# The distances stage as straight programs with one load queue and early first keys; the router's logit copies one turn later

## What was changed

In `distances`, VectorE, ScalarE, GpSimd and SyncE get programs written out for all 16 passes, with no loops; TensorE keeps one loop of 128 rounds of four tiles. The clears at the start of the stage are gone but for one column, and so are the fake first copies that they served, and GpSimd's small gate instruction. ScalarE's rows are loaded in five parts of three, not four of four, and by SyncE. The keys of the first four tiles are loaded first and by themselves, and the rest of the keys after all rows. GpSimd's rows come in two parts, the first while its last tile is still running. VectorE's last step of a tile's chain has its own semaphore, so TensorE waits for that. In `route`, the logits of pair k-2, not k-1, are copied in turn k.

```diff
+    PARTS = [(n, n + 3) for n in range(0, N_SCALAR, 3)]
+    P_PARTS = [(0, 3), (3, N_POOL)]
...
 @block.sync
+            load_keys(0, 0, early=True)
+            for part in range(2):
+                load_front(part, 0)
+            for part in range(len(PARTS)):
+                load_scalar(part, 0)
+            for part in range(2):
+                load_back(part, 0)
+            load_keys(0, 0, first=EARLY)
+            load_keys(0, 1)
+            for h in range(PASSES):
+                for t in range(TILES):
+                    if h + 1 < PASSES:
+                        last = TILES - 1
+                        if t == last - 3:
+                            sp.wait_ge(chain, CHAIN * h + N_FRONT + STEPS * (last - 1) + 2 * SOME - 1)
+                            load_front(0, h + 1)
+                            sp.wait_ge(chain, CHAIN * h + N_FRONT + STEPS * last)
+                            load_front(1, h + 1)
+                        if t == last - 2:
+                            sp.wait_ge(chain, CHAIN * h + N_FRONT + STEPS * last + SOME)
+                            load_back(0, h + 1)
+                            sp.wait_ge(acc_done, TILES * (h + 1))
+                            load_back(1, h + 1)
+                        if t == last:
+                            for part, (first, end) in enumerate(PARTS):
+                                sp.wait_ge(abs_done, N_SCALAR * (TILES * h + last) + end)
+                                load_scalar(part, h + 1)
+                    leave(TILES * h + t)
...
 @block.gpsimd
-                pool.wait_ge(p_turned, TILES * h + t + 1)
-                pool.tensor_tensor(gate[:, :], gate[:, :], gate[:, :], ALU.add)
+                if g >= RING:
+                    pool.wait_ge(p_turned, g - RING + 1)
...
+                    if t == TILES - 1 and h + 1 < PASSES:
+                        for part, (_, end) in enumerate(P_PARTS):
+                            if n == end - 2:
+                                pool.wait_ge(max_done, maxes + end - 1)
+                                load_rows(part, h + 1)
...
 @block.tensor
-            with pe.Fori(0, 2 * HELD) as h:
-                with pe.Fori(0, LOOP - 1) as j:
-                    for u in range(RING):
-                        tile(h, j, u)
+            with pe.Fori(0, ALL // RING) as j:
                 for u in range(RING):
-                    tile(h, LOOP - 1, u)
+                    tile(j, u)
...
 @block.scalar
-            def load_part(n, i, half):
-                first, end = PARTS[n]
-                act.dma_start(aq_sb[:, first:end, :], rows_of(SCALAR_AT[half] + first, end - first, i)
-                              ).then_inc(aq_in[n], 16)
...
 @block.vector
-            dve.memset(gate[:, :], 0.0)
-            dve.memset(acc[:, :, :], 0.0)
-            dve.memset(d_sb[:, 1:RING, :, :], 0.0)
-            dve.memset(d_ps[:, :, :], 0.0).then_inc(preset, 1)
+            dve.sem_inc(d_copied, 2)
+            dve.memset(acc[:, :, 0:1], 0.0).then_inc(preset, 1)
...
 def route(nc, t1, attended, routerT, ident, base, uT, weights):
-                if k:
-                    take_logits(k - 1)
+                if k >= 2:
+                    take_logits(k - 2)
                 make_base(k)
+            take_logits(NP - 2)
             take_logits(NP - 1)
```

More of the change, by code:

```diff
@@ L1574, in distances @@
     PERIOD = N_FRONT + N_BACK
-    CHAIN = TILES * PERIOD
-    CHAIN0 = PERIOD
+    STEPS = PERIOD - 1
+    CHAIN = TILES * STEPS
+    PASSES = 2 * HELD
+    ALL = PASSES * TILES
+    EARLY = 4
     assert N_FRONT == N_BACK and RING * N_SCALAR % TURN == 0
-    PARTS = [(0, 4), (4, 8), (8, 12), (12, N_SCALAR)]
+    PARTS = [(n, n + 3) for n in range(0, N_SCALAR, 3)]
     SOME = N_FRONT // 2
+    P_PARTS = [(0, 3), (3, N_POOL)]
     with ExitStack() as ctx:
@@ L1606, in distances @@
         less_in = a.sem("less_in")
+        early_in = a.sem("early_in")
         preset = a.sem("preset")
@@ L1610, in distances @@
         chain = a.sem("chain")
+        acc_done = a.sem("acc_done")
         abs_done = a.sem("abs_done")
@@ L1617, in distances, with rows_of @@
         back_in = [a.sem(f"back_in{u}") for u in range(RING)]
-        EMPTY = LEAD + 1
-        TURNED0 = EMPTY * N_SCALAR
         block = a.block()
         ks_tiles = ks.rearrange("(t p) m -> p t m", p=P)
-        def rows_of(first, count, i):
-            return rows2[first:first + count, bass.ds(i * QW, QW)].partition_broadcast(P)
+        def rows_of(first, count, h):
+            i = h // 2
+            return rows2[first:first + count, i * QW:(i + 1) * QW].partition_broadcast(P)
         @block.sync
@@ L1645, in load_front @@
[L1645 to L1667, removed]
@@ L1669, in half_tiles @@
-            def half_tiles(i, half, after):
-                h = 2 * i + half
-                with sp.Fori(0, LOOP - 1) as j:
-                    for u in range(RING):
[L1673 to L1710, removed]
@@ L1711, in _, with load_keys @@
-            for u in range(RING):
-                sp.wait_ge(stored[u], 16 * (2 * HELD * LOOP + 1))
+            def load_keys(batch, half, first=0, early=False):
+                tiles = slice(first, EARLY if early else TILES)
+                for sb, at, count, ready in ((dks_sb[:, half, :, :], FRONT_AT[half], PERIOD, dks_in[half]),
+                                             (aks_sb[:, half, :, :], E + SCALAR_AT[half], N_SCALAR, aks_in[half]),
+                                             (less_sb, 2 * E, 2, less_in)):
+                    if half == 0 or ready is not less_in:
+                        sp.dma_start(sb[:, tiles, :], ks_tiles[:, batch * TILES + tiles.start:batch * TILES + tiles.stop,
+                                                               at:at + count]
+                                     ).then_inc(early_in if early else ready, 16)
@@ new lines, in load_front, with load_back, load_scalar @@
+            def load_front(part, h):
+                n = SOME * part
+                sp.dma_start(fq_sb[:, n:n + SOME, :], rows_of(FRONT_AT[h % 2] + n, SOME, h)).then_inc(fq_in[part], 16)
+            def load_back(part, h):
+                n = SOME * part
+                sp.dma_start(bq_sb[:, n:n + SOME, :], rows_of(BACK_AT[h % 2] + n, SOME, h)).then_inc(bq_in[part], 16)
+            def load_scalar(part, h):
+                first, end = PARTS[part]
+                sp.dma_start(aq_sb[:, first:end, :], rows_of(SCALAR_AT[h % 2] + first, end - first, h)
+                             ).then_inc(aq_in[part], 16)
@@ new lines, in place, with leave @@
+            def place(g):
+                i, t = g // (2 * TILES), g % TILES
+                return out_tiles[:, i * QT:(i + 1) * QT, t * P:(t + 1) * P]
+            def leave(g):
+                u = g % RING
+                sp.wait_ge(d_copied, 2 + g + 1)
+                sp.dma_start(place(g), d_sb[:, u, :, :]).then_inc(stored[u], 16)
+                if g + 3 < ALL and (g + 3) // TILES % 2:
+                    b = (g + 3) % RING
+                    if g:
+                        sp.wait_ge(stored[b], 16 * ((g - 1) // RING + 1))
+                    sp.dma_start(d_sb[:, b, :, :], place(g + 3)).then_inc(back_in[b], 16)
@@ new lines, in _ @@
+            load_keys(0, 0, early=True)
[26 more added lines that the diff above has]
+                    leave(TILES * h + t)
+                batch = 2 * h // PASSES
+                if h % 2 == 0 and batch < (2 * h + 4) // PASSES < B:
+                    load_keys(batch + 1, 0)
+                if h % 2 and batch < (2 * h + 2) // PASSES < B:
+                    load_keys(batch + 1, 1)
@@ L1721, in load_keys, with load_rows, tile @@
                                                          POOL_AT[0]:POOL_AT[0] + 2 * N_POOL]).then_inc(pks_in, 16)
-            def load_rows(i, half):
-                pool.dma_start(pq_sb[:, :, :], rows_of(POOL_AT[half], N_POOL, i)).then_inc(pq_in, 16)
-            def tile(h, half, batch, t):
+            def load_rows(part, h):
+                first, end = P_PARTS[part]
+                pool.dma_start(pq_sb[:, first:end, :], rows_of(POOL_AT[h % 2] + first, end - first, h)
+                               ).then_inc(pq_in[part], 16)
+            def tile(h, t):
+                g = TILES * h + t
                 u = t % RING
-                sums = 1 + N_POOL * (TILES * h + t)
-                maxes = (N_POOL - 1) * (TILES * h + t)
+                half = h % 2
+                sums = N_POOL * g
+                maxes = (N_POOL - 1) * g
                 k2 = [pks_sb[:, t, half * N_POOL + n:half * N_POOL + n + 1] for n in range(N_POOL)]
                 def larger(n, to):
+                    if t == 0:
+                        for part, (first, _) in enumerate(P_PARTS):
+                            if n == first:
+                                pool.wait_ge(pq_in[part], 16 * (h + 1))
                     return pool.tensor_scalar(to, pq_sb[:, n, :], BIG, k2[n], ALU.min, ALU.max)
@@ L1739, in add @@
```

(181 more changed lines are left out.)

25 lines of the change are left out of this document (2 added, 23 removed).

## The program it belongs to

```python
def _l1(q, k, v):
    d = jnp.sum(jnp.abs(q[:, :, None, :] - k[:, None, :, :]), axis=-1)   # 64 rows e, 4096 x 4096 a batch
    return jnp.einsum('bnm,bme->bne', jax.nn.softmax(-d, axis=-1), v)
...
logits = tokens.astype(jnp.float32) @ router_w.astype(jnp.float32).T     # 8192 tokens, 8 experts
probs = jax.nn.softmax(logits, axis=-1)
rw, re = jax.lax.top_k(probs, TOP_K)
```

## Baseline

| what | before |
|---|---|
| time, median of 3 runs | 14612.3 us (14610.94 to 14617.33) |
| the profiled execution: its own time, its span | 14618.19 us, 14616.6 us |
| TensorE matmul busy, of the span | 13540.2 us (93%) |
| VectorE busy | 12131.8 us (83%) |
| ScalarE busy | 11397.9 us (78%) |
| GpSimd busy | 8168.2 us (56%) |
| first and last ScalarE difference of `distances` | 2097.3 us, 10299.3 us |
| first and last logit copy of `route` | 13503.8 us, 13675.8 us |

### Its profile

How to read it: one execution, slowest core, us unless ns; L and a number is a source line. 1 busy time by engine, 2 the same in 40 slices (tenths; PEclk the granted TensorE clock), 3 DMA queues, 4 the chain that set the end, 5 groups by cost and what they waited for, 6 DMA issues and landing times. The chain is left out here.

```text
span 14616.6 us, 283359 instructions
## 1 busy us (share of the span) xinstructions
PE 13540.2 (93%) x98944; PEld 11978.7 (82%) x98944; DVE 12131.8 (83%) x14911; ACT 11397.9 (78%) x13109; POOL 8168.2 (56%) x5726
## 2 busy tenths in 40 slices
PE   8999659999999999999999999999998878898699
PEld 6878449999999999999999999999886667787466
DVE  3444669999999999999999999999788989787444
ACT  3323349999999999999999999999777778798122
POOL 0000259999999999999999999999000000000100
PEclk9999779999999999999999999999999999999799
DMA  3010441332222223313313322222100045100310
GB/s 100 16 33 15 119 128 35 110 96 73 76 88 90 66 83 95 103 42 103 102 34 107 97 69 80 90 87 69 35 25 27 26 159 215 36 25 25 103 31 25
DMA packets 1105866, 1073.36 MB, mean 73 GB/s; under 512 B 132464, under 2 KB 981552, under 8 KB 1096592
## 3 DMA queue, kind: packets, MB, share of 16 engines
q1 hardware_dynamic: 1019632, 760.95, 17.2%
q0 software_dynamic: 53792, 178.82, 4.0%
q10 hardware_dynamic: 31744, 125.83, 2.7%
HBM read 677.04 MB, written 388.43 MB: 73 GB/s over the span
## 5 line engine op out<-in xcount | busy, mean ns | idle before, releaser
L1834 ACT ACTIVATE distances_diff<-distances_aq,distances_aks 128x1024 f32<-128x1024 f32 x7680 | 8029.2, 1246 | 246.2 <-PE distances_d_ps L1791 131.1
L1791 PE MATMUL distances_d_ps<-ident,distances_diff 128*128 128x128 f32 x61440 | 7237.1, 276 | 229.0 <-DVE distances_d L1905 94.8
L1791 PEld LDWEIGHTS distances_d_ps<-ident,distances_diff 128*128 128x128 f32 x61440 | 6720.6, 142 | 679.1 <-ACT distances_diff L1834 434.5
L1738 POOL TENSOR_TENSOR distances_p_acc<-distances_p_acc,distances_p_max 128x1024 f32<-128x1024 f32 x2048 | 4893.7, 2390 | 49.0 <-POOL distances_p_acc L1738 0.9
L1870 DVE SCALAR_TENSOR_TENSOR distances_m_ps<-distances_fq,distances_dks,distances_m_ps 128x1024 f32<-128x1024 f32 x2560 | 3282.9, 1282 | 11.8 <-DMA distances_fq<-rows 9.2
L1870 DVE SCALAR_TENSOR_TENSOR distances_m_ps<-distances_bq,distances_dks,distances_m_ps 128x1024 f32<-128x1024 f32 x2560 | 3281.3, 1282 | 10.9 <-DMA distances_bq<-rows 8.6
L1733 POOL TENSOR_SCALAR distances_p_max<-distances_pq,distances_pks 128x1024 f32<-128x1024 f32 x2048 | 2287.1, 1123 | 0.0
L401 PE MATMUL attend_o_ps<-attend_v,attend_t 128*128 128x256 f32 x4096 | 957.4, 379 | 0.0
L721 POOL DMA_DIRECT2D attended<-l_o x64 | 45.7, 715 | 1566.3 <-DVE l_o L919 1521.1
L897 DVE TENSOR_TENSOR l_t<-l_t_ps,l_t 128x512 fp32r<-128x512 f32 x1024 | 690.3, 687 | 211.7 <-ACT l_t L950 204.0
L401 PEld LDWEIGHTS attend_o_ps<-attend_v,attend_t 128*128 128x128 f32 x4096 | 747.9, 190 | 88.2
(11 more groups left out here) (212 smaller groups left out, 17588.0 us busy)
## 6 DMA issues: line engine op xcount, KB each, us to landing
dist<-distances_d SPq DMA_DIRECT2D x512, 512.0 KB, 3.6
distances_d<-dist SPq DMA_DIRECT2D x256, 512.0 KB, 5.0
l_s<-dist SPq DMA_DIRECT2D x32, 4096.0 KB, 12.2
distances_aq<-rows ACTq DMA_DIRECT2D x48, 2048.0 KB, 13.7
distances_fq<-rows SPq DMA_DIRECT2D x32, 1536.0 KB, 12.9
distances_bq<-rows SPq DMA_DIRECT2D x32, 1536.0 KB, 15.1
distances_pq<-rows POOLq DMA_DIRECT2D x16, 2560.0 KB, 19.2
parts<-project_sT POOLq DMA_DIRECT2D x64, 576.0 KB, 4.4
```

The lines of the kernel that those rows point to most:

```text
L1738: pool.tensor_tensor(p_acc[:, u, :], p_acc[:, u, :], p_max[:, n % 3, :], ALU.add).then_inc(sum_done, 1)
L1791: mm = pe.matmul(d_ps[:, par, t * P:(t + 1) * P], src[:, t * P:(t + 1) * P], ident[:, :], is_transpose=True, start=start and t * P % BANK ...
L1834: act.activation(diff[:, (N_SCALAR * t + n) % TURN, :], aq_sb[:, n, :], ACT.Abs, bias=aks_sb[:, half, t, n:n + 1], scale=0.5).then_inc(abs ...
```

## On the chip

Run time went down by 1.3%.

The kernel after the change took 14424.33 us (median of 4 runs, 14420.67 to 14428.53), the kernel before beside it 14614.81 us (14610.94 to 14618.43): 190.5 us less, a ratio of 0.987 with a 95% interval of 0.9853 to 0.9887. The forecast was 14467 us, 145 us less.

What follows compares the result with a forecast made beforehand. The prediction took ScalarE and TensorE to bound the distances stage inside a pass, with gains only at borders, start and router: 75 + 18 + 52 = 145 us, giving 14467 us, 8 times in 10 between 14400 and 14535.

Steps and rivals of the forecast that it cites:

- Router, forecast 52 us: In the router, VectorE's 80.4 us of waits in 32 logit copies vanish one turn later, limited by DMA share; 52 us.
- a floor of 3.8 us a turn: In the router, a DMA share of 0.67 means a turn of 5.6 us can't fall below 3.8 us.
- Borders, forecast 75 us: Between passes, one warm TensorE loop removes its restart stall, but row loads then show; 5 us a border, 75 us over 15.
- The new wait was put at 5 us a border: At each border, ScalarE's rows (7.9 MB, 30 us at 259 GB/s), with GpSimd's beside them, cause a 5 us wait.
- nearly 10: A border before the change: ScalarE busy 40.35 of 50 us, so nearly 10 us, mainly TensorE's 7.29 us on "issue".
- The slower way that was named: At each border, SyncE's in-order loads behind stores make ScalarE wait 25 us: 14767 us; chance of slower by over 0.2%: 0.04.
- Start, forecast 18 us: At the distances stage's start, only fake copies, clears and the wait for full keys go, since all rows must arrive; 18 us.
- The change alters none of that work: Inside a pass, ScalarE's and TensorE's work, 1.04 us a difference and 15.6 us a tile, stays unchanged; no gain there.

## Afterwards

### Why the time came out at 14424 us: a forecast with the right main terms and three sizes off

The measured gain of 190.5 us has two main causes: the router's logit copies one turn later (78 us by the trace, and 79.2 us when this reordering was made alone in the kernel before), and the borders and start of the distances stage (78 us by the trace). The rest is 24 us from the place of a buffer and 11 us in a stage that nobody touched.

**Router, forecast 52 us, measured 78 us: mis-sized.** The step that failed: the share of busy DMA engines, 0.67 at a turn of 5.6 us, was read as a floor of 3.8 us a turn (a turn is one pair of token tiles). The trace after has turns of 3.03 us (94.0 us over 31), 314 GB/s against 171 GB/s over the copies' stretch before, with a DMA share of 1.01 against 0.62. The same byte cost less engine time when more were asked for: 171/0.62 is 276 GB/s, 314/1.01 is 311 GB/s. VectorE's wait for TensorE before these copies fell from 80.4 us to 2.7 us in that stretch, so nearly the whole wait could be gained: what had held the turn was the chain from VectorE through TensorE and ScalarE back to VectorE. What limits a turn now was not tested. VectorE is busy 87.54 of 95 us and the DMA share is 1.01, so either may be the next floor.

**Borders, forecast 75 us, measured 53 us: mechanism right, size off.** Between two of the 16 passes (a border) the rows are loaded anew. The prediction said that TensorE's outer loop stands for 7.3 us where it starts anew there, that one loop removes this, and that a wait for ScalarE's rows would then show. All three hold. With TensorE's nested loops put back alone, its stalls came back (12 of them, 85.5 us, at most 8.5 us) and the kernel took 14467.9 us, 43.6 us more. With ScalarE's rows loaded for the first pass only the kernel took 14318.6 us, 105.8 us less, and ScalarE ran 7640 differences without a gap. The new wait was put at 5 us a border; a border costs 7.5 us in all after the change. It had cost 11.0 us, not "nearly 10", so the gain is 3.5 us, not 5. TensorE's loop is 2.4 us of these 3.5 by the trace of the run that put it back. Of the rest, a part is ScalarE's own loop over query blocks, which the prediction did not name: before, ScalarE had stood on "issue" for 29.6 us at four borders, and with its loops put back alone the kernel took 14440.9 us, 16.6 us more, with the last difference of the stage 10 us later. The Trainium skill, on its page "Runtime: NRT & Kernel Launch", section "Instruction fetch mechanics", says that TensorE holds 2048 instructions and that a taken branch out of the fetched window waits for a fetch. The trace fits this, counting matmuls and weight loads alone: a round of four tiles is 4 x 17 x 8 = 544 matmuls and as many weight loads, 1088 instructions, and shows no gap on "issue" where it repeats; with the two written rounds of the outer loop, 2176, there are stalls at its start. No run varied the length of the loop, so the fetch as their reason stays an inference.

**The slower way that was named came at one border of fifteen.** The prediction put 0.04 on a slower kernel, and the way to it was that SyncE issues ScalarE's rows in order behind its stores; a wait of 25 us at every border would have made 14767 us. At the first border this happened: SyncE asked for the rows at 2595.28 us, 1.05 us after a store and some 11 us after the first of them were free, and ScalarE was idle for 17.0 us. At the other fourteen it was idle for 6.3 us each. With ScalarE issuing its own loads again the kernel took 14416.1 us, 8.2 us less, with 3.0 us idle at the first border and 89.5 us instead of 87.9 us at the other fourteen together. The Trainium skill, on its page "DMA: Bandwidth & Descriptors", section "Issuing engines are not separate DMA queues", says that transfers end up on the same 16 DMA engines whichever engine started them. These fourteen borders agree: the same 7.9 MB cost nearly the same wait from either issuer.

**Start, forecast 18 us, measured 25 us.** The fake copies and full clears went, ScalarE's first difference came at 2060.2 instead of 2097.3, and VectorE's first sum, which waits for the back rows that are loaded last, was put through at 2098.3 where the first tile had started at 2118.5. The term is the right one and too small; some 1.6 of the 25 us are the faster differences of pass 0 (480 of them at 3.3 ns), and its other parts (clears, early keys, order of loads) were not run apart.

**"The change alters none of that work" inside a pass: this step failed, 24 us.** The prediction put nothing for the 15 differences of a tile, since the change does not touch them. Removing GpSimd's gate instruction also removed its tile of four bytes in a partition, which had stood in front of ScalarE's differences, VectorE's sums and the output tiles. The pitch of a difference, from the start of one to the start of the next, fell from 1.0437 to 1.0404 us. With the tile allocated again and no instruction added, the pitch was 1.0435 to 1.0446 us and the kernel took 14452.7 us, 28.4 us more. The straight program is not the cause: with ScalarE's loops put back the pitch stayed at 1.0404 us, and what was lost lay where the loop turns.

**The L2 attention, 11 us, was in no forecast and stays open.** The same code took 895.8 us before, 895.2 us with the router's change alone, and 883.7 to 885.3 us in all six kernels with the changed distances. It comes with that change, but not with the loops of TensorE or ScalarE, the issuer of ScalarE's loads or the four-byte tile, as it stayed when each of these was put back. In the middle of the stage the instructions of TensorE, VectorE and ScalarE have the same mean durations, to 1 ns, in both kernels, so it is the waits between them that shrank. What did that was not found.

The terms missed in both directions: -22 us at the borders, +7 at the start, +26 in the router, and +24 and +11 in the two places for which nothing was put down. The time still came to lie 43 us from the forecast and inside its range of 14400 to 14535 us. That the misses of the three named terms nearly cancel, to 11 us, is luck; most of the 43 us is the 35 us of the other two.

### What to carry to other kernels

A wait that closes a ring through three engines can be worth its full length: move the consumer one turn later before doubting it over a DMA share, which is no fixed price per byte. A stall and a load at the same place hide each other, so removing one gives the difference, and the load comes up as the next limit. Where one engine issues loads and stores in order, look at each border, the first above all, for a load that stands behind a store. Where a tiny tile sits among large buffers, allocate it last, or look at the duration of one instruction before and after.

### What the runs showed of the hardware

- Four bytes in a partition, allocated in front of ScalarE's output buffer, raised the median difference from 1137 to 1247 ns, the longest from 1171 to 1434 ns, and the pitch by 3 to 4 ns. ScalarE's input rows lie in front of that tile and did not move; its output, VectorE's sums and the output tiles did, and which of them matters was not separated.
- The share of busy DMA engines is not proportional to the bytes: 0.62 at 171 GB/s and 1.01 at 314 GB/s for the same transfers of the router.
- Returning to the start of a long loop cost TensorE up to 8.5 us (12 stalls, 85.5 us) and ScalarE 4.5 to 6.5 us (five stalls); a loop of 1088 matmuls and weight loads repeated with no gap.
